# Low half of the RNN input from GpSimd to VectorE, and a new deal of the long operations over the steps of a block

## What was changed

- The low half of the RNN's input (`x_lo`) is made by VectorE instead of GpSimd, but for that of block 1; TensorE waits for the new semaphore.
- The steps of `x_hi`, `x_lo` and of the expert pieces are others, and differ between blocks 1 to 8 and the later ones; the later blocks take 4 expert pieces instead of 5.
- ScalarE seeds the bank of the output gate ahead of the RNN's two tanh instead of behind them.
- `low_hi` and `low_lo` write along d and read along r with a stride, instead of the other way round; `low_lo` halves the work by r.
- The x products are dealt out over 8 steps by a table, and the shared halves of some steps are others.

```diff
-        EXPERT_WINDOWS = (1, 9, 12, 13, 15)
         PIECES = 2 * E * N_MATRIX
+
+        def low_block(it):
+            return 1 <= it <= 2 * E
+
+        def expert_window(it, u):
+
+            if it == 0:
+                return None
+            windows = EXPERT_LOW if low_block(it) else EXPERT
+            if u not in windows:
+                return None
+            before_ = min(it - 1, 2 * E) * len(EXPERT_LOW) + max(it - 1 - 2 * E, 0) * len(EXPERT)
+            i = before_ + windows.index(u)
+            return i if i < PIECES else None
...
                 if n >= H and n % H < 2:
                     split_x1(n // H - 1, n % H)
-                places = X_LO if blk else X_LO_FIRST
-                if blk < NB - 1 and r in places:
-                    x_lo(blk + 1, places.index(r))
+                if blk == 0 and r in X_LO_FIRST:
+                    x_lo(1, X_LO_FIRST.index(r))
...
                     lstm_cell(it, u)
                     seed_f(it * U + u)
+                    seed_o(it * U + u)
                     if not last:
                         rnn_step(it + 1, u)
-                    seed_o(it * U + u)
                     if not first:
                         for m in done_tiles(it, u):
                             shared_full(it * M + m, m)
                     seed_ig(it * U + u)
-                    if it < NB - 2 and u in X_HI:
-                        x_hi(it + 2, X_HI.index(u))
+                    x_at = X_HI_LOW if low_block(it) else X_HI
+                    if it < NB - 2 and u in x_at:
+                        x_hi(it + 2, x_at.index(u))
...
-                nc.scalar.activation(rows[:, HI, bass.ds(g, 1)].rearrange("p o r d -> p d (o r)"),
-                                     low_f[:].rearrange("p (d r) -> p d r", r=R), ACT.Copy, scale=S_LOW
+                nc.scalar.activation(rows[:, HI, bass.ds(g, 1)].rearrange("p o r d -> p (o r) d"),
+                                     low_f[:].rearrange("p (d r) -> p r d", r=R), ACT.Copy, scale=S_LOW
                                      ).then_inc(s["a_low"], 1)
...
+            def x_lo(blk, c):
+
+                dve.wait_ge(s["a_xr"], 2 * blk + c)
+                V.tensor_tensor(XR[:, LO, c], X[:, c, :, blk * U:(blk + 1) * U].rearrange("p b t -> p t b"),
+                                XR[:, HI, c], ALU.subtract).then_inc(s["v_xl"], 1)
...
-                d = slice(k * LOW_D // 2, (k + 1) * LOW_D // 2)
-                part_ = lambda h: rows[:, h, bass.ds(g, 1)].rearrange("p o r d -> p d (o r)")[:, d]
-                V.scalar_tensor_tensor(part_(LO), low_f[:].rearrange("p (d r) -> p d r", r=R)[:, d], S_LOW, part_(HI),
+                r = slice(k * R // 2, (k + 1) * R // 2)
+                part_ = lambda h: rows[:, h, bass.ds(g, 1)].rearrange("p o r d -> p (o r) d")[:, r]
+                V.scalar_tensor_tensor(part_(LO), low_f[:].rearrange("p (d r) -> p r d", r=R)[:, r], S_LOW, part_(HI),
                                        ALU.mult, ALU.subtract).then_inc(s["v_lowlo"], 1)
...
                     lstm_step(it, u, not last)
                     if last and u in extras:
                         extras[u]()
+                    x_at = X_LO_LOW if low_block(it) else X_LO
+                    if it < NB - 2 and u in x_at:
+                        x_lo(it + 2, x_at.index(u))
...
-                if blk:
-                    pe.wait_ge(s["p_xr"], blk * 2 + 1)
+                if blk > 1:
+                    pe.wait_ge(s["v_xl"], (blk - 1) * 2)
+                elif blk:
+                    pe.wait_ge(s["p_xr"], 3)
...
-                    if n % H == 0:
-                        f_x(turn, 0)
-                        f_x(turn, 1)
-                    elif n % H == 1:
-                        o_x(turn, 0, n)
-                    elif n % H == 2:
-                        o_x(turn, 1, n)
-                        ig_x(turn, 0)
-                        ig_x(turn, 1)
-                    else:
-                        ig_x(turn, 2)
-                        ig_x(turn, 3)
+                    for gate, i in X_TILES[n % G]:
+                        if gate == "f":
+                            f_x(turn, i, n)
+                        elif gate == "o":
+                            o_x(turn, i, n)
+                        else:
+                            ig_x(turn, i)
...
-HALVES = [0, 3, 2, 2, 2, 3, 2, 2, 0, 3, 2, 2, 2, 3, 2, 2]
-HALVES_LOW = [0, 3, 2, 3, 2, 3, 2, 2, 0, 3, 2, 2, 1, 2, 2, 3]
+HALVES = [0, 2, 3, 2, 2, 3, 2, 2, 0, 2, 3, 2, 2, 3, 2, 2]
+HALVES_LOW = [0, 2, 3, 2, 3, 3, 2, 3, 0, 2, 3, 2, 1, 1, 2, 3]
...
-X_HI, X_LO = (10, 12), (12, 13)
+X_HI, X_LO = (10, 14), (11, 15)
+X_HI_LOW, X_LO_LOW = (9, 13), (10, 15)
...
+X_TILES = [[("f", 0)], [("f", 1), ("o", 0), ("o", 1)], [("ig", 0)], [("ig", 1), ("ig", 2), ("ig", 3)],
+           [("f", 0), ("f", 1)], [("o", 0)], [("o", 1), ("ig", 0), ("ig", 1)], [("ig", 2), ("ig", 3)]]
+EXPERT, EXPERT_LOW = (1, 5, 8, 13), (1, 6, 9, 12, 14)
```

More of the change, by code:

```diff
@@ L213, in build_program @@
             pe_cond v_cond a_cond v_gate pe_gate a_gate v_xr v_x2p v_sum
-            a_xr p_xr pe_rx pe_r v_rz a_rh  p_rlo p_x1 p_x1h p_x1l
+            a_xr p_xr v_xl pe_rx pe_r v_rz a_rh  p_rlo p_x1 p_x1h p_x1l
             ld_gate_bias p_gate_bias a_ig_seed a_f_seed a_o_seed pe_ig pe_f pe_o v_oz a_ig a_f v_fc v_c2 a_tc v_hh v_h2 v_hl v_x2
@@ L680, in block_steps @@
                             shared_hi(it * M + m, m)
[L681 to L685, removed]
+                    i = expert_window(it, u)
+                    if i is not None:
+                        act.wait_ge(s[f"ld_e{i % N_MATRIX}"], 16 * (i // N_MATRIX + 1))
+                        weight_hi(expert_piece(i // N_MATRIX, i % N_MATRIX))
                     lstm_cell(it, u)
                     seed_f(it * U + u)
+                    seed_o(it * U + u)
                     if not last:
                         rnn_step(it + 1, u)
-                    seed_o(it * U + u)
                     if not first:
@@ L1064, in block_steps @@
                         low_lo(it - 2, LO_LATER.index(u))
[L1065 to L1068, removed]
+                    i = expert_window(it, u)
+                    if i is not None:
+                        weight_lo(SHARED_SPLIT + i, expert_piece(i // N_MATRIX, i % N_MATRIX))
             block_steps(0, True, False)
@@ L1484, in ig_x, with f_x @@
                 lstm_x(IG[turn % 2][:, i * H * B:(i + 1) * H * B], IG_TILES[i], turn, turn < 2, i == 0)
-            def f_x(turn, i):
+            def f_x(turn, i, n):
                 pe.wait_ge(s["p_x1l"], C * (turn + 1))
@@ L1491, in f_x @@
                 if turn:
-                    pe.wait_ge(s["a_f"], (turn - 1) * H + 1)
+                    pe.wait_ge(s["a_f"], n + 1)
                 at = (turn % F_SLOTS * C + i) * H * B
@@ L1539, in _ @@
                     else:
-                        f_x(0, r - FIG_STEP - NIG)
+                        f_x(0, r - FIG_STEP - NIG, 0)
             for i in range(C):
```

## What the kernel has to compute

```python
h_next = jnp.tanh(h @ Wh + xw_t)                       # RNN, 256 steps; x = x + its states
h_bar = xp_t + prev_h @ Wh                             # LSTM, 256 steps; x = x + its states
i, f, o = [jax.nn.sigmoid(h_bar[:, k * H:(k + 1) * H]) for k in range(3)]
g = jnp.tanh(h_bar[:, 3 * H:4 * H])
next_c = f * prev_c + i * g
next_h = o * jnp.tanh(next_c)
...
shared = gelu(x @ sw1 + sb1) @ sw2 + sb2               # experts are of the same form
out = sum_of_two_chosen_experts + shared
...
w = h @ W2 + bias2                                     # weights of the low-rank adapter
```

## Baseline

| | before |
|---|---|
| time, median of 3 runs | 1085.19 us (1084.79 to 1086.38) |
| profiled execution | 1085.34 us, span 1083.2 us |
| TensorE busy in the span | 1038.9 us (96%) |
| VectorE, ScalarE, GpSimd busy | 828.3, 630.0, 302.5 us |
| stretch 150 to 300 us: TensorE, VectorE, ScalarE, GpSimd | 146.0, 126.1, 107.2, 59.7 us of 150 |
| stretch 690 to 1000 us (chosen experts): TensorE | 309.5 us of 310 |
| LSTM steps between 100 and 600 us | 205, so 12.8 blocks of 16 |

### Its profile

How to read it: one execution, slowest core, us unless ns; L and a number is a source line. 1 busy time by engine, 2 the same in 40 slices (tenths; PEclk the granted TensorE clock), 3 DMA queues, 4 the chain that set the end, 5 groups by cost and what they waited for, 6 DMA issues and landing times. The chain is left out here.

```text
span 1083.2 us, 52234 instructions
## 1 busy us (share of the span) xinstructions
PE 1038.9 (96%) x20286; PEld 934.6 (86%) x20286; DVE 828.3 (76%) x3538; ACT 630.0 (58%) x2495; POOL 302.5 (28%) x892
## 2 busy tenths in 40 slices
PE   6889999999999999999999988999999999999998
PEld 5879889889889988989998976888888888888887
DVE  6677888888888888887787787876666666676797
ACT  4556767777767777777776755333333333343476
POOL 2533343433443344344344300640000000000041
PEclk8659999999999999999999999999999999999999
DMA  8401202211211210010001110000000000000022
GB/s 266 101 23 52 72 18 63 67 27 53 67 36 49 63 28 15 17 28 19 13 4 27 15 15 13 2 2 2 2 2 2 2 2 1 2 3 2 3 94 82
DMA packets 54905, 36.75 MB, mean 34 GB/s; under 512 B 25560, under 2 KB 53514, under 8 KB 54668
## 3 DMA queue, kind: packets, MB, share of 16 engines
q1 hardware_dynamic: 54060, 33.12, 10.8%
q10 hardware_dynamic: 608, 0.30, 0.1%
HBM read 28.42 MB, written 4.98 MB: 31 GB/s over the span
## 5 line engine op out<-in xcount | busy, mean ns | idle before, releaser
L645 ACT ACTIVATE gel<-bank,seq 128x256 f32<-128x256 f32 x256 | 121.2, 473 | 215.1 <-PE bank L1278 211.4
L1276 PE MATMUL bank<-GH,WE 128*128 128x256 f16 x768 | 209.4, 273 | 3.1 <-DVE GH L892 2.2
L1276 PE MATMUL bank<-XHL,WE 128*128 128x256 f16 x768 | 209.4, 273 | 2.8 <-DVE XHL L871 1.2
L1278 PE MATMUL bank<-XHL,WE 128*128 128x256 f16 x768 | 209.5, 273 | 0.0
L1278 PE MATMUL bank<-GH,WE 128*128 128x256 f16 x768 | 209.4, 273 | 0.0
L1277 PE MATMUL bank<-XHL,WE 128*128 128x256 f16 x768 | 209.4, 273 | 0.0
L1277 PE MATMUL bank<-GH,WE 128*128 128x256 f16 x768 | 209.3, 273 | 0.0
L1276 PE MATMUL bank<-seq 128*128 128x64 f16 (+2 forms) x1216 | 165.8, 204 | 10.7 <-DVE oz L927 10.3
L435 POOL TENSOR_TENSOR RH<-rf,RH 128x32 f16<-128x32 f32 x256 | 72.0, 281 | 368.2 <-ACT RH L585 368.0
L1278 PE MATMUL bank<-seq 128*128 128x64 f16 (+2 forms) x1216 | 166.4, 204 | 0.0
L1277 PE MATMUL bank<-seq 128*128 128x64 f16 (+2 forms) x1216 | 166.3, 204 | 0.0
(11 more groups left out here) (215 smaller groups left out, 3107.8 us busy)
## 6 DMA issues: line engine op xcount, KB each, us to landing
stage<-in_L_cond_ew SPq DMA_DIRECT2D x64, 128.0 KB, 2.1
stage<-in_L_cond_W SPq DMA_DIRECT2D x32, 256.0 KB, 3.7
XHL<-in_x SPq DMA_DIRECT2D x8, 512.0 KB, 9.2
out<-WE SPq DMA_DIRECT2D x16, 256.0 KB, 2.2
stage<-in_L_cond_sw SPq DMA_DIRECT2D x2, 1024.0 KB, 6.5
scratch<-rows SPq DMA_DIRECT2D x96, 8.0 KB, 2.2
stage<-in_L_cond_Wx SPq DMA_DIRECT2D x1, 1024.0 KB, 9.7
stage<-in_L_cond_Wh SPq DMA_DIRECT2D x1, 1024.0 KB, 11.8
```

The source lines that it names most:

```text
L645: nc.scalar.activation(gel[:, m % 2, :], banks[m % len(banks)][:, 0:256], ACT.Gelu_apprx_tanh, scale=scale, bias=bias).then_inc(s["a_g"], 1)
L1276: MM(out_, w(HI), x(HI), start=start, stop=False, skip_group_check=True)
L1278: return MM(out_, w(HI), x(LO), start=False, stop=stop, skip_group_check=True)
```

## Measured

Change in run time: -2.3%.

The kernel after took 1059.85 us (median of 4 runs, 1059.17 to 1060.83) against 1084.99 us (1084.52 to 1086.38) before; the ratio is 0.9767, with a 95% interval of 0.975 to 0.9784. That is 25 us less, three times the 8 us that were forecast, and outside the range.

What follows compares the result with a forecast made beforehand. TensorE, working in program order, was taken to set the recurrent stage's time, with some 30 us of pauses recoverable at most. The sum 1085.2 - 5.5 - 4.5 + 2 gave 1077 us, range 1066 to 1086.

Steps and rivals of the forecast that it cites:

- three kinds of pauses: TensorE's weight loads, 100 to 600 us: 12.2 us for the LSTM state, 12.1 us before input products, 6.1 us for seeding.
- seeding the output gate's bank earlier: ScalarE, before the RNN's tanh: nearly all of 6.1 us in 26 pauses expected back, 5 to 6 us.
- emptier steps 12 to 14: x copy off step 12, expert piece off 13; with the faster low-rank copies, 3 to 6 us saved.
- faster low-rank copies: Contiguous writes put at half the time: 8 x 0.7 us on ScalarE, 16 x 0.35 us on VectorE, only partly counting.
- the low half on VectorE: 26 low halves of the RNN input, about 0.45 us each, 12 us in all, mostly inside VectorE's idle time.
- a step with less cover: Step 13 loses one of two shared halves covering the gate wait; with the low halves, 1 to 3 us cost.
- The pauses of steps 13 and 14: Output gate's x products, 0.43 us pauses: the summed gate is late because ScalarE and VectorE are full there.
- New steps for the long operations: Moving an x copy off step 12 and an expert piece off 13: 3 to 6 us, together with contiguous low-rank copies.
- The new deal of TensorE's work: Step 13 loses one of two shared halves, covering less of the gate wait; 1 to 3 us cost including the low halves.

## Looking back

### Why the prediction was wrong

It had the right side and the right stage, and forecast 8 us where 25 us came. Its ceiling of some 30 us, the sum of three kinds of pauses ahead of TensorE's weight loads between 100 and 600 us, held: they shrank by 20.1 us. What it had wrong is what ends them. The sum was: 5.5 us from seeding the output gate's bank earlier, 4.5 us from emptier steps 12 to 14 and faster low-rank copies, less 2 us for the low half on VectorE and a step with less cover. Times of variants below are medians, and differences go by each variant's ratio to the kernel before that was timed beside it.

**The step that failed most clearly: the low half of the RNN's input was booked as a cost.** The prediction counted what VectorE gets to do (0.45 us each, in fact 0.60 us) and set nothing against it for what GpSimd no longer does. But while GpSimd subtracted 128x256 elements for 0.81 us, VectorE's short instructions with both inputs in SBUF stood still: 0.77 and 0.79 us instead of 0.19 us, two in each block, on the path from the gates to the LSTM's next state. With the move alone the kernel took 1074.45 us, 9.7 us less than before; with the low half alone given back to GpSimd the new kernel lost 8.1 us; and with the move and a GpSimd subtraction of two constants that nobody waits for it took 1088.3 us, 13.5 us more than with the move alone. That last one shows that no semaphore and no late result is needed, and in it no matmul and no weight load waited for GpSimd: the two engines hold each other up where they read at the same time. The sign of this term was wrong, and the trace of before had it in view. The mean of the input gate's product was 237 ns there between 100 and 600 us, against 185 to 193 ns of three other products of its size, and its longest ones end with GpSimd's subtraction.

The Trainium skill says this in "SBUF — State Buffer", sections "Who interferes with whom" and "Summary: rules for kernel authors": a VectorE instruction with two SBUF inputs contends with a GpSimd instruction that reads SBUF, and whichever comes second is fully blocked until the first is through. The traces agree: 0.77 us instead of 0.19 us beside a GpSimd subtraction of 0.81 us. That a GpSimd instruction that only writes does no harm, as the page has it, no run here shows.

**The pauses of steps 13 and 14 were put down to full engines.** The prediction said that the output gate's input products pause there because ScalarE and VectorE are full. In the kernel before that was not the reason in blocks 1 to 8: in steps 13 and 14 the input gate's product began 0.03 us behind the tanh that it needs, on average, and it was GpSimd's subtraction that then stretched it or the product behind it. With the subtraction moved and every long operation left at its old step, the pauses ahead of those input products (the LSTM's products with x) fell from 12.1 to 3.3 us between 100 and 600 us. Full engines had a part in blocks 9 to 14: there, with the move alone, the input gate's product still began 0.64 and 0.42 us behind its tanh in steps 13 and 14.

**New steps for the long operations: size too small.** 3 to 6 us were forecast, together with the faster low-rank copies. With the old steps put back alone, the new kernel lost 14.4 us (1074.27 us). Here the long VectorE instructions do stand in front of the short ones of the chain: in one step of that variant the input gate's product started 0.76 us behind the tanh that it needs, behind a row of four instructions of 0.41 to 0.60 us, and ScalarE stood idle for 1.04 us. But one of the four came into that step with the new deal of TensorE's work. In step 14 of blocks 1 to 8 the delay behind the tanh was 0.88 us on average with the old steps and the new deal, 0.28 us with the old steps and the old deal, and 0.05 us in the kernel after. So the new steps are worth 14.4 us in the new kernel, and nothing was run that shows their worth in the old one. What a long operation costs depends on whether VectorE is free when the tanh arrives.

**The seed: right pause, wrong worth.** Its pauses of 0.23 us went, 6.1 us of them between 100 and 600 us, but alone the early seed saved 1.6 us where 5 to 6 were booked. The later steps of the block were bound by VectorE's late results: in step 13 of blocks 1 to 8 the sum of the output gate now started 1.94 us into the step instead of 1.77 us, still behind a product held up by GpSimd, and 3.5 us of the pauses came back. A pause on TensorE is only worth its length where TensorE is what the next step waits for.

**The new deal of TensorE's work was booked as a cost, 1 to 3 us together with the low half**, for step 13's lost cover. With the old deal put back alone the new kernel was 6.1 us slower (1065.2 us). Step 13 needed less cover: the sum of the output gate started 1.26 us into it instead of 1.77 us before. What else the deal gained in blocks 1 to 8 stays open.

**The main cause.** The kernel became 25 us faster because VectorE's short LSTM instructions, which each next state waits for, come in time in the last steps of a block. The path from before to after has three measured parts: the low half off GpSimd, 9.7 us; the seed, the deal and the faster low-rank copies on top, 1.2 us more by the ratios (1074.27 us against 1074.45 us), which the measurement cannot tell from nothing; and then the new steps of the long operations, 14.4 us. In the first part the short instructions were held up by GpSimd's read; in the last they stood mostly behind VectorE's own long instructions, and for 0.18 to 0.22 us of step 13 behind ScalarE's. The parts are not independent: the second one sums gains and the row of long instructions that the deal makes beside the old steps, and the deal was worth 6.1 us once the long operations stood elsewhere. What the low-rank copies contributed by themselves (661 instead of 1335 ns on ScalarE, 378 instead of 721 ns on VectorE) was not tried. A sign of it stands in step 15 of blocks 1 to 8, where the ScalarE copy stands ahead of the tanh: with the slow copy the tanh began 1.03 us into the step (the move alone), with the fast one and the old steps 0.77 us.

### What to carry to other kernels

Count what an idle-looking GpSimd costs VectorE: look for short VectorE instructions whose length varies, and lay them beside GpSimd's in the timeline; the hold-up stands inside the instruction's time, not as idle time ahead of it, and no wait names it. In a recurrence, put long operations of an in-order engine where the chain does not need that engine soon, and judge it by the time between the operand's arrival and the start of the chain's instruction. A pause removed in one step of a recurrence is worth its length only if the following steps are not bound by something else, so such changes are worth timing together as well as one by one.

### What the runs showed of the hardware

- A GpSimd subtraction with SBUF inputs of 0.81 to 0.85 us makes VectorE instructions with two SBUF inputs wait: 0.77, 0.79, 0.65 and 0.58 us instead of 0.18 to 0.20 us, in three kernels and at steps 11, 13 and 14.
- It also goes the other way. Where VectorE's 0.49 us instruction was already running, GpSimd's subtraction took longer, and the instruction behind it still had to wait (the kernel after with the low half given back to GpSimd, step 15):

```profile
346.40 0.49 DVE L827 SCALAR_TENSOR_TENSOR WE<-stage,WE 128x256 f16<-128x256 f32 x1
...
346.57 1.00 POOL L463 TENSOR_TENSOR seq<-X,seq 128x256 f16<-128x256 f32 x1
...
346.81 0.81 DVE L944 SCALAR_TENSOR_TENSOR ig<-tig 128x32 f32<-128x32 f32 x1
```

- Shorter GpSimd instructions do the same, and the kernel after still has them: 24 of its 216 input gate products between 100 and 600 us lie beside GpSimd's pair of 128x64 subtractions, and are 3.6 us longer in all than so many of the median length. No run took these away.
- VectorE's sum of two PSUM columns kept its 0.21 us in all 7 cases between 100 and 600 us in which it started during GpSimd's subtraction of two constants.
- Where the write was contiguous and the read strided, instead of the other way round, the same low-rank copy took half the time: 661 for 1335 ns on ScalarE, 378 for 721 ns on VectorE.
